# Input patterns rounded and split in eight pieces over the fifth to twelfth step instead of nine from the fourth on

**Profiler page.** One profiled execution on the slowest core, in us unless ns is written; L12 is line 12 of the kernel. 1 busy time (PEld: TensorE's weight loads), 2 busy tenths in 40 slices (PEclk: granted clock), 3 DMA queues, 4 the chain that ended last, 5 costly groups with the idle time before them and its releaser, 6 DMA issues.

```text
span 184.7 us, 4530 instructions; the slowest of 8 cores (180.4 to 184.7 us)
## 1 busy us (share of the span) xinstructions
PE 163.2 (88%) x1702; PEld 117.5 (64%) x1711; DVE 111.7 (61%) x398; ACT 85.7 (46%) x240; POOL 42.6 (23%) x77
## 2 busy tenths in 40 slices
PE   6867694999999999999999999999777988878791
PEld 2324484798978989887788888888534434334360
DVE  4248994599898989985251419001177848737733
ACT  3056616477979779795626555545400023110000
POOL 5041302191744738344115410000000000000000
PEclk9999998799999999999999999999999999999879
DMA  6997993003113030330000000000999306980003
GB/s 137 254 247 257 239 266 119 0 5 114 42 75 117 7 114 9 110 113 4 0 0 4 0 2 0 0 0 4 279 284 328 135 4 173 329 296 2 4 4 114
DMA packets 10853, 19.33 MB, mean 105 GB/s; under 512 B 1184, under 2 KB 7888, under 8 KB 10448
## 3 DMA queue, kind: packets, MB, share of 16 engines
q1 hardware_dynamic: 10480, 18.80, 33.5%
q10 hardware_dynamic: 352, 0.25, 0.6%
HBM read 18.52 MB, written 0.52 MB: 103 GB/s over the span
## 4 chain that ended last, share of the span: by engine, by line
PE 70%; DMA 13%; DVE 8%; issue 3%; SPq 2%; ACT 1%; DVEq 0%; ACTq 0%
PE ps_f L797 33%; PE ps_s L797 9%; PE ps_o L797 9%; DMA wmod_sb<-wmod 7%; DMA pat_raw<-pat_t 7%; PE ps_qk L797 6%; DVE reached L1581 4%; PE ps_v L797 4%; PE ps_t L890 3%; PE ps_t L797 2%; PE ps_f L890 2%; DVE flags L1609 2%; PE ps_v L1056 1%; PE ps_qk L890 1%; SPq L505 1%
## 5 line engine op out<-in xcount | busy, mean ns | idle before, releaser
L655 ACT ACTIVATE ps_f<-ps_f 128x512 f32<-128x512 f32 x31 | 18.1, 583 | 21.5 <-PE ps_f L797 21.5
L797 PE MATMUL ps_f<-h_hi,pat_hi 128*128 128x512 f32 x62 | 24.6, 397 | 0.0
L797 PE MATMUL ps_f<-h_hi,pat_lo 128*128 128x512 f32 x62 | 24.2, 391 | 0.0
L797 PE MATMUL ps_f<-h_lo,pat_hi 128*128 128x512 f32 x62 | 24.2, 390 | 0.0
L797 PEld LDWEIGHTS ps_f<-reached,ones_b 128*128 128x128 bf16 x304 | 9.6, 96 | 16.0 <-DVE reached L1581 16.0
L797 PE MATMUL ps_t<-filler,ones_b 128*128 128x512 bf16 x50 | 16.5, 400 | 1.4 <-ACT oa L789 0.5
L797 PE MATMUL ps_f<-reached,ones_b 128*128 128x15 bf16 x304 | 11.6, 171 | 5.0 <-DVE reached L1581 4.8
L559 POOL TENSOR_TENSOR rstd<-var_eps,nhalf 128x1 f32<-128x1 f32 x16 | 8.8, 552 | 28.0 <-DVE var_eps L1236 28.0
L797 PEld LDWEIGHTS ps_f<-h_hi,pat_lo 128*128 128x128 f32 x62 | 11.6, 188 | 2.6
L797 PEld LDWEIGHTS ps_f<-h_hi,pat_hi 128*128 128x128 f32 x62 | 11.6, 188 | 2.4
L797 PEld LDWEIGHTS ps_f<-h_lo,pat_hi 128*128 128x128 f32 x62 | 11.6, 188 | 2.2
(11 more groups left out here) (245 smaller groups left out, 379.1 us busy)
## 6 DMA issues: line engine op xcount, KB each, us to landing
wp_own<-wp_t SPq DMA_DIRECT2D x7, 512.0 KB, 3.4
wp_over<-wp_t SPq DMA_DIRECT2D x1, 2560.0 KB, 12.2
pat_raw<-pat_t SPq DMA_DIRECT2D x1, 2048.0 KB, 12.1
wp_over<-wp_t SPq DMA_DIRECT2D x1, 2048.0 KB, 19.0
outpat_sb<-outpat SPq DMA_DIRECT2D x1, 2048.0 KB, 16.1
wmod_sb<-wmod SPq DMA_DIRECT2D x1, 1024.0 KB, 12.8
wout_sb<-wout_t SPq DMA_DIRECT2D x1, 1024.0 KB, 9.5
wmod_sb<-wmod SPq DMA_DIRECT2D x1, 512.0 KB, 5.9
```

The source lines that it names most:

```text
L655: act.activation(group_bank(n)[:, :], group_bank(n)[:, :], ACT.Gelu, accum_out=acc[:, b, j, half:half + 1]).then_inc(gelu_done, 1)
L797: return pe.matmul(out_ap, lhsT, rhs, start=start, stop=stop, skip_group_check=True)
```

**Old kernel.**

| | us |
|---|---|
| median of 3 timed runs | 184.54 |
| lowest | 184.12 |
| the profiled execution's own time | 186.46 |
| its span on the slowest core (core 0) | 184.7 |
| spans of the eight cores | 180.4 to 184.7 |
| TensorE busy, core 0 | 163.2 (88%) |
| VectorE busy, core 0 | 111.7 (61%) |
| ScalarE busy, core 0 | 85.7 (46%) |
| GpSimd busy, core 0 | 42.6 (23%) |

**Task.**

```python
# x: (4, 1024, 256); 16 heads of 16; n_input 2048, n_process 1024, n_output 2048
h = _layernorm(x) * (1 + ca) + sa
x = x + ga * attention(h)          # silu(q), silu(k), rope, causal product without softmax, gate, layernorm, Wo
h = _layernorm(x) * (1 + cb) + sb
# feed-forward part, on h:
input_acts = gelu(jnp.einsum('bsd,nd->bsn', h, input_patterns))
input_acts_seq = input_acts.mean(axis=1)
top_input_acts, top_input_idx = jax.lax.top_k(input_acts_seq, 256)
input_repr = zeros.at[brow, top_input_idx].set(top_input_acts)
process_acts = gelu(input_repr @ process_input_weights.T)
# top 128 of them, softmax, weighted process_values, gelu with output weights, top 256, output_patterns
x = x + gb * broadcast(out_per_seq)
```

**Modification.** The first piece of the patterns is worked in step 5 instead of step 4, so ScalarE rounds it at the end of step 4 instead of step 3. There are eight pieces of 256 columns instead of nine of 227 or 228. The last piece stays in step 12. `pat_piece` and `pat_pieces_of`, which give a step's columns and the number of pieces that a block of patterns needs, follow from the range.

```diff
--- before.py
+++ after.py
@@ -63,7 +63,7 @@
 ROUNDS = 32 // DIGIT
 HALF = 16
 
-PAT_STEPS = range(4, 13)
+PAT_STEPS = range(5, 13)
 X_PIECES = (1, 2, 4)
 BATCHES = ((0, 1), (1, 2), (2, 4), (4, 6), (6, 8))
 HALF_ROUNDS = HALF // DIGIT
```

**Outcome.** The edit saved 1.3% of the run time.

The changed kernel took 182.86 us (median of 5 runs, 182.07 to 183.88) against 184.63 us before (median of 5 runs, one of 369.5 us, the others 184.12 to 185.61). The ratio on record is 0.9871, with a 95% interval of 0.9825 to 0.9916; the two medians alone divide to 0.990. The profiled execution took 183.88 us with a span of 182.1 us. All ratios here, and the medians of the experiments, leave out executions that another state of the chip had disturbed.

The account below looks back on a forecast made before the run. The prediction took a transfer to bound the slowest core there, and TensorE the later steps. Idle 2.3 us plus clock about 1.3 us gave 3.6 us, counted as 2.2 off 184.54 us: 182.3 us, between 180.7 and 184.3 us.

Parts of the forecast that it names:

- the wait for the patterns: Slowest core, before hT: ScalarE stands 4.47 us at the first piece until 29.12 us; the change should remove this.
- the rival that the spared work gave the gain: Follow-up rival, fourth step: half the gain is spared work; turn or next step 0.5 to 1 us later; no chance given.
- 3.6 us on core 0: Predicted gain on core 0: 2.3 us of TensorE idling plus about 1.3 us of the work lost by clock.
- the idle stretch: TensorE on the slowest core, waiting for hT: idle 2.33 us, all of it to go.
- the loss by the clock: TensorE after its idling: clock 0.60 and 0.65 over 2.5 and 2.0 us, 1.7 us lost, about 1.3 recovered.
- the 3.7 us between the spans of core 0 and core 2: Whole kernel: 184.7 against 181.0 us, said to be the same sum as the gain and to bound it.
- The discount to 2.2 us: Whole kernel: 3.6 us counted as 2.2, because cores differ and timed runs probably wait less than the profiled one.
- The larger pieces: ScalarE's eight pieces, an eighth larger each: 0.58 us becomes about 0.65 us, hidden mostly behind TensorE.
- The way to the other side: Timed runs: patterns land early everywhere, nothing won, larger pieces delay hT 0.07 us in eight steps: 185.1 us.

**Why the prediction was right, and where its sum was off.**

**The main cause was read correctly: the wait for the patterns.** The prediction said that ScalarE, which works in order, stood at a transfer that nobody needed yet, and that TensorE idled behind it and then ran at a lower clock. So it was. Before the change, on the cores where the 2 MB of patterns landed late, ScalarE stood at the end of the third step until they were there (the prediction calls it the fourth): 4.47 us on the slowest core, until 29.12 us. The first piece of rounding was ahead of hT, ScalarE's next work for TensorE, so TensorE stood 2.33 us, and ran at a granted clock of 0.60 to 0.65 afterwards. After the change the piece is due at 34.3 us, long after the landing, and no core waits. The time went from 184.63 to 182.86 us, a ratio of 0.9871 (0.9825 to 0.9916); the prediction was 182.3 us within 180.7 to 184.3, and within 2% had the chance of 0.86.

That it is the wait is shown from four sides. With the wait taken away by an earlier transfer of that piece's columns, and all the work left in place, the kernel is faster too (183.7 against 185.0 us). With eight pieces but the wait kept it is not (185.7 against 185.0 us). With the transfer issued later, so that all cores waited 11 to 14 us, it took 198.4 us (against 185.0 us). And with the work of the first piece put back into the changed kernel without the wait, the stages are as long as in the changed kernel to 0.03 us. This last is the one that excludes the rival that the spared work gave the gain; the times alone do not.

An engine that works in order turns a wait for data that nobody needs yet into a wait of everything behind it. The trace is the witness: hT needed nothing from the patterns. The Trainium skill says of the queues of ScalarE, VectorE and GpSimd, on its page "PSUM — Partial Sum Buffer", section "Engine vs sequencer instructions", that they are strict FIFO; the rows of this case agree, with hT at 29.61 us behind a piece that began at 29.12 (core 0 before, timeline of ScalarE):

```profile
29.61 0.79 ACT L677 ACTIVATE hT<-ps_t,modT 128x128 f32<-128x128 f32 x2
```

**3.6 us on core 0 was a little short: 4.1.** The prediction put the idle stretch at 2.3 us and the loss by the clock at 1.7, of which 1.3 would come back. Take the turn, TensorE turning q and k of a tile once in each step. Core 0 before took 10.41 us from the turn of the fourth step to the next, the seven other cores 8.67 to 8.75: beside the usual 8.70 the clock had cost 1.71 us. The turn of the fifth step on core 0 before, whose turn of the fourth started at 30.54 us:

```profile
40.95 0.66 PE L890 MATMUL ps_t<-first_sb,qk_rot 128*128 128x128 f32 x4
```

After the change core 0 takes 28.43 to 37.13, 8.70 us, so all of it came back there, not 1.3 of 1.7. Measured from tg, ScalarE's last work of the third step, core 0 is 6.27 - 3.87 = 2.40 us quicker to the turn and 1.71 us quicker to the next: 4.1 us. Its span fell by 184.7 - 180.3 = 4.4 us. The prediction also set its 3.6 beside the 3.7 us between the spans of core 0 and core 2 and called them the same sum. They are near each other by luck: core 0's turn of the fifth step came 40.95 - 36.89 = 4.06 us after core 2's, and core 2 then lost 0.4 us against it.

**The discount to 2.2 us was the weakest step, and what it came to was in part luck.** The prediction cut 3.6 us to 2.2 because the time is that of the slowest core and because the timed runs lay below the profiled one. The cut was right in kind: 184.63 - 182.86 = 1.8 us was measured where 2.2 had been said. But no row gave its size, and the prediction had none for what the other cores set. Those rows were there. A core's turn in the fourth step comes at the later of tg + 3.87 us and start on the patterns + 1.42 us; the change takes away only the second. The first lay between 26.97 and 29.93 us among the eight cores after, from two causes: when x and the weights have landed, and whether the clock fell in the third step. The slowest core after shows the second. Its turn of the third step started at 20.53 us and core 0's at 20.51, but it reached tg at 26.06 us and core 0 at 24.56: from 20 to 24 us its granted clock was 0.50 and core 0's 1.00. Its turn of the fourth step, at 29.93 us, is only 0.6 us before that of the old slowest core, 30.54. In the two profiled executions the slowest span fell by 184.7 - 182.1 = 2.6 us: 0.6 to this turn, 1.7 from it to the next, where the clock had been low, and 0.3 in all that follows. The prediction took core 2's 181.0 us for what a core without delay needs. The slowest of eight is later than that.

**The size is not fixed.** The same changed kernel on two further occasions measured 0.9897 (0.979 to 1.0004) and 0.9987 (0.9952 to 1.0023) of the kernel before; beside the second of these the changed kernel with the spared work put back, which does not wait either, measured 0.9933 (0.9896 to 0.9969). On that occasion the kernel before had fewer long cores: 8 of its 152 core spans were over 182.5 us, against 18 of 112 on the other; the changed kernel had 1 of 80 and 1 of 24, and none of 40 in the first measurement. That a rarer delay leaves less to gain fits with these counts, but the kernel before was not traced there, so it is not shown. The forecast was 182.3 / 184.54 = 0.988, and the first measurement met it; on the last occasion it would have been too large. The stages of the traces settle the cause; what it is worth in time was measured from 0.1% to 1.3%.

**The larger pieces cost nothing, as forecast.** ScalarE's piece went from 0.58 to 0.62 us (0.65 was said), and the later steps stayed at 7.91 us each; on core 0, TensorE is busy all 14.00 us from 46 to 60 us. The way to the other side, pieces that hold up hT by 0.07 us in eight steps, did not occur: with eight pieces and the old start the steps were 7.91 to 7.94 us, as in the kernel before.

**What to carry to other kernels.**

Look for a wait for a transfer in the program of an engine that works in order, and ask what stands behind it and whether that needs the data. Work that is not needed for six more steps costs nothing one step later, and an engine kept from it for 4.5 us can stop the one that bounds the kernel. When a chip's cores run alone, judge such a change by the slowest of them and its own last arrival (here the later of tg + 3.87 us and the patterns + 1.42 us on each core), not by the gain of the core that showed the wait; and take the traces of all cores, for the stages are alike to some hundredths of a microsecond as long as the granted clock is the same, where the times are not alike to a whole one. Look at that clock also in the stages ahead of the one that was changed: here it made the new slowest core.

**What the runs showed of the hardware.**

The cost of an idle stretch in TensorE's clock did not follow its length. Taken as what the next turn (TensorE's turning of q and k, once a step) comes later than the usual 8.70 us, a stop of 2.33 us cost core 0 of the kernel before 1.71 us, by a granted clock of 0.60 and 0.65. A stop of 1.98 us cost its core 6 no more than 0.05 us (timeline of TensorE, and the stretch behind it at clock 1.00):

```profile
30.73 0.63 PE L890 MATMUL ps_t<-first_sb,qk_rot 128*128 128x128 f32 x4 [1.98 <-ACT hT L677]
39.48 0.66 PE L890 MATMUL ps_t<-first_sb,qk_rot 128*128 128x128 f32 x4
```

```profile
30.50:33.00 2.50, 2.27 (x13) 2.06 (x14) 2.38 (x9) 2.44 (x10) 1.17 (x3) 1.00 0.40 151
33.00:35.00 2.00, 2.00 (x16) 1.32 (x14) 1.77 (x7) 1.30 (x4) 0.12 (x1) 1.00 0.00 0
```

With eight pieces from the fourth step a stop of 1.47 us cost core 6 a clock of 0.52 and 10.34 - 8.70 = 1.64 us, and a stop of 2.33 us cost core 7 9.97 - 8.70 = 1.27 us. With the transfer of the patterns issued later, the eight cores stood 9.0 to 12.1 us and then lost 1.5 to 2.9 us by the clock; the largest loss followed a stop of 9.18 us, the smallest one of 12.04 us. A clock of 0.5 of full speed is 1.2 instead of 2.4 GHz. The Trainium skill says on its page "TensorE: Matmul & The Clock Gate", section "What's actually happening", that the throttled state is the default and activity releases it, and that the point of change varies from run to run. The rows agree with the first in that the clock was low behind these stops and came back to 1.00 while TensorE worked. That the cost changes from stop to stop fits with the second, but no run here shows that this is the reason.
